# Second attention of a four-part Flamingo layer: a new order of work within a step, queries and keys turned a step sooner

## The chip, the cores and the metric

The kernel runs on one core of one Trainium2 chip. The metric is the time of one execution on the device in microseconds (us), lower is better. The core's engines are TensorE (PE in the rows, its weight loads PEld), VectorE (DVE), ScalarE (ACT), GpSimd (POOL) and SyncE (SP), which issues transfers. Each works off its own list of instructions in the order written; semaphores hold an instruction back until another engine has counted far enough.

## What is computed

The program is a layer of four parts, run one after the other: a gated cross-attention with a router, a mixture of experts, a second gated cross-attention, and a feed-forward part. The change touches the second attention only. Of the reference, that part is:

```python
def _ln(t, w, b):
    m = jnp.mean(t, axis=-1, keepdims=True)
    v = jnp.var(t, axis=-1, keepdims=True)
    return (t - m) * jax.lax.rsqrt(v + EPS) * w + b

def _attn(q, k, v):
    s = jnp.einsum('bhqd,bhkd->bhqk', q, k) * SCALE
    p = jax.nn.softmax(s, axis=-1)
    return jnp.einsum('bhqk,bhkd->bhqd', p, v)
...
k_dca = _ln(kv_dca[:, :, 0], kn_dca_w, kn_dca_b)
...
q = _ln((x @ Wq + bq).reshape(b, s1, H, HD), qn_w, qn_b)
...
k = _ln(kv[..., :HD], kn_w, kn_b)
...
ctx = ctx + DCA_WEIGHT * ctx_dca
return ctx @ Wo + bo
```

There are 16 blocks (batch entries) of 256 rows, 512 columns, and 16 heads of 32 columns. Each head attends to 240 ordinary keys and, in a softmax of its own, to 16 more ("dca"); the two results are added. The input is layer-normalized first, and the result goes through a gate onto the input.

## The kernel before

The work of the second attention is in `gated_normed_attention` (L1360). Four heads make a group, a group has two pairs of heads, so that a block has 4 groups and 8 pairs. A **step** of the program handles one pair; eight steps make a block, and 128 steps plus some at either end make the stage. The steps are written out, with no loop on the chip. A step number below is counted within a block, 0 to 7; step 7 of one block is followed by step 0 of the next.

In step u every engine does its share of several pairs at once:

- TensorE (`step` at L1703) makes the scores of pair u+1 (`scores`, L1649, written into one of two score buffers `sc`), turns the normalized probabilities of pair u-2 in two halves (`turn_p`, L1661; both halves go through one buffer, `ptb`, so that the second half waits until ScalarE has copied the first), in even steps multiplies by the values (`values`, L1671), and does projections for neighbouring blocks (`unit`, L1600). It also turns a group's normalized queries and keys (`turn_qk`, L1641).
- VectorE (`step` at L2002) takes projections out of their buffers (`take`, L1950), finds the negated maxima of the scores of pair u+1 (L2042 to L2045), inverts the sums of pair u-1 (L2033), adds the experts' rows for a block to come (`add_expert`, L1910), and works at the roots for queries and keys (`links`, L1936).
- ScalarE (`step` at L1777) takes the exponentials of pair u in two halves (`exps`, L1759), copies the turned probabilities of pair u-2 (`copy_pt`, L1770), scales the turned queries and keys into `qk` (L1793), and rounds the values' result (L1800).
- GpSimd (`step` at L1838) multiplies the probabilities of pair u-1 by the inverse sums (L1847, L1849), multiplies the queries and keys of a group by their roots ("scale", L1862), adds residuals, and gathers the experts' rows.

Projections stand in a table (`plan`, L1439 to L1468), as "early" or "late" in a step. By steps of a block: 0 has both halves of the first query tile (q0) of the next block, 1 both halves of q1, 2 the value tile v1, 3 the value tile v0, 4 both halves of the first output tile (o0) of the block before, 5 both of o1, 6 the first key tile (k0) of the block after next, 7 the second (k1) and the turn of that block's inputs (`turn_x`). A half or a key or value tile is six matmuls of 512 columns. The queries and keys of groups 0 to 3 are turned in steps 6, 0, 2 and 4, and group g is used by the scores made in the step after.

All projections and turns of queries and keys share two PSUM rooms, `pj[0]` and `pj[1]`. `ORDER` (L1484) is the cycle in which they take turns; each waits until the one two places ahead has been taken out of its room (`wait_room`, L1579, `before`, L1490).

Of the kernel before, what the change touches and what calls it, by code (L numbers as in the profile page):

```python
# [10 lines left out]
ACT = mybir.ActivationFunctionType  # L11
# [1348 lines left out]
def gated_normed_attention(nc, x_in, y_sorted, weights, slots, x_out, ctx_rows, dca_hi, dca_lo, kv_dca, gate, ln_cols, ident, raw_in, raw_out, in_hi, in_lo, after, ahead, tag):  # L1360
# [11 lines left out]
    with ExitStack() as ctx:  # L1372
# [90 lines left out]
        for g in range(GROUPS):  # L1463
            plan(2 * g - 3, "scale", g)
            plan(2 * g - 2, "qk", g)
# [18 lines left out]
        ORDER = ("q0", "qk1", "q1", "qk2", "v1", "v0", "o0", "qk3", "o1", "k0", "qk0", "k1", "x0", "x1")  # L1484
        OF = {"q0": 1, "qk1": 0, "q1": 1, "qk2": 0, "v1": 1, "v0": 1, "o0": -1, "qk3": 0, "o1": -1, "k0": 2, "qk0": 1, "k1": 2, "x0": 2, "x1": 2}
# [87 lines left out]
        def _(pe):  # L1573
# [129 lines left out]
            def step(i, u):  # L1703
                if u == -1:
                    pe.wait_ge(dca_taken, 4)
                if pair(i, u + 1):
                    scores(i, u + 1)
                past = LOOP * i + u - (B * PAIRS - 1)
                if u % 2 == 0 and pair(i, u - 4):
                    values(i, (u - 4) // 2)  # L1710
                    if past == 3:
                        for use in ("o0", "o1"):
                            last_out(i, u // PAIRS - 1, use, [GROUPS - 1])
                if past == 0:
                    turn_ahead(0)
# [8 lines left out]
                for bb, use, half in due(i, u, "early"):  # L1724
                    unit(i, bb, use, half)
                for bb, g in due(i, u, "qk"):
                    turn_qk(i, bb, g)
# [6 lines left out]
                for bb, use, half in due(i, u, "late"):  # L1734
                    unit(i, bb, use, half)
# [8 lines left out]
        def _(act):  # L1744
# [31 lines left out]

            def step(i, u):  # L1777
# [7 lines left out]
                for j in range(2):  # L1785
                    if pair(i, u):
                        exps(i, u, j)
                    if j == 1:
                        for bb, g in due(i, u, "qk"):
                            act.wait_ge(ready["qk"], GROUPS * (2 * i + bb) + g + 1)  # L1790
                            of = room(f"qk{g}")
                            for n, cols in enumerate((slice(0, S), slice(S, S + DCA), slice(S + DCA, 2 * S))):
                                l = nc.scalar.activation(qk[:, g % 2, cols], of[:, cols], ACT.Identity, bias=ln_sb[:, 2 * n + 1:2 * n + 2], scale=ln_sb[:, 2 * n:2 * n + 1])  # L1793
                            l.then_inc(taken["qk"], 1)
# [85 lines left out]
        def _(dve):  # L1880
# [121 lines left out]
            def step(i, u):  # L2002
# [7 lines left out]
                for bb, use in due(i, u, "take"):  # L2010
                    if use == "q0":
                        take(i, bb, use)
# [4 lines left out]
                for bb, in due(i, u - 1, "turn"):  # L2017
                    b = 2 * i + bb
                    for j, use in enumerate(("x0", "x1")):
                        dve.wait_ge(xt_hid, 2 * b + j + 1)  # L2020
                        low(xt_lo[:, 2 * j:2 * j + 2], room(use)[:].rearrange("p (c s) -> p c s", c=2), xt_hi[:, 2 * j:2 * j + 2]).then_inc(taken[use], 1)
                for bb, half in due(i, u, "hsum"):
# [3 lines left out]
                                    AX.X, ALU.add).then_inc(hsum_done, 1)  # L2026
                for bb, in due(i, u, "stats"):
                    statistics(i, bb)
                links(i, u, 1)
# [6 lines left out]
                links(i, u, 2)  # L2036
# [10 lines left out]
                links(i, u, 3)  # L2047
                for bb, k, t in due(i, u, "sum"):
                    add_expert(i, bb, k, t)
                if u == -8:  # L2050
                    prepare_queries()
                links(i, u, 4)
# [4 lines left out]
                for bb, use in due(i, u, "take_late"):  # L2057
                    take(i, bb, use)
                if u in (-7, -3):
                    take_dca((u + 7) // 4)  # L2060
                links(i, u, 5)
# [386 lines left out]
```

## Time and profile before

| | |
|---|---|
| median of 3 runs | 3731.57 us (3730.55 to 3732.28) |
| the profiled execution | 3731.69 us |
| its span, first to last instruction | 3729.9 us |
| TensorE busy | 3581.6 us, 96% of the span |
| VectorE, ScalarE, GpSimd busy | 59%, 49%, 41% |
| second attention, about | 2242 to 2985 us |

The profiled execution lasts 1.8 us longer than its span. Busy time of an engine is the union of its instructions' times; matmuls overlap each other, and their ends are modelled, so that a TensorE that reads as busy can still be waiting a little. The distance from the start of one instruction to the start of the next is the surer measure of what something costs on TensorE.

### The profile page before, as it was taken

The numbers are of one execution on the slowest core, as the hardware profiler recorded it, in microseconds if no ns is written. First come the engines' busy times: TensorE is split into PE (matmuls) and PEld (weight loads), VectorE is DVE, ScalarE is ACT, GpSimd is POOL, SyncE is SP. The second block draws the span as 40 slices with busy tenths as digits, with TensorE's granted clock in tenths as the row PEclk, the third lists the DMA queues.
The fourth block names the chain that finished last, engine by engine and source line by source line (L and its number), as shares of the span: only waits on it lengthen the run. The fifth ranks groups of instructions, "written<-read, shape, count | busy, mean of one in ns | idle before, by whom it ended". The sixth has DMA issues, their size and how long they took to land. (4 is left out here: it accounts for less than half of the span.)

```text
span 3729.9 us, 68005 instructions
## 1 busy us (share of the span) xinstructions
PE 3581.6 (96%) x23268; PEld 3103.4 (83%) x23268; DVE 2182.2 (59%) x5411; ACT 1822.4 (49%) x4698; POOL 1531.7 (41%) x1536
## 2 busy tenths in 40 slices
PE   7999999999999998699999997999999899999999
PEld 7999999999999997699999985666666578877777
DVE  6666666556666665566666676777777542222221
ACT  4444445544444443455555544777777632222222
POOL 3333333534444443465566644766666430000000
PEclk9999999999999999899999998999999899999999
DMA  4566665316666661666666652221221120000000
GB/s 153 177 224 222 228 224 214 126 57 218 217 217 217 217 224 51 234 240 227 239 233 240 231 189 94 67 64 60 65 64 61 40 82 23 23 23 23 23 23 23
DMA packets 227766, 520.16 MB, mean 139 GB/s; under 512 B 12273, under 2 KB 28914, under 8 KB 223474
## 3 DMA queue, kind: packets, MB, share of 16 engines
q1 hardware_dynamic: 122866, 296.36, 22.8%
q10 hardware_dynamic: 94432, 187.71, 13.6%
q0 software_dynamic: 10272, 33.63, 2.7%
q8 instruction: 104, 1.70, 0.2%
q14 instruction: 92, 0.75, 0.1%
HBM read 266.52 MB, written 251.13 MB: 139 GB/s over the span
## 5 line engine op out<-in xcount | busy, mean ns | idle before, releaser
L672 POOL TENSOR_SCALAR a_prob<-a_prob,a_rinv 128x256 f32<-128x256 f32 x512 | 471.3, 931 | 836.0 <-DVE a_rinv L855 836.0
L619 ACT ACTIVATE a_prob<-a_prob,a_low_bias 128x256 f32<-128x256 f32 x512 | 256.5, 502 | 458.6 <-DVE a_low_bias L846 458.6
L1118 PE MATMUL e_gb<-e_xt_hi,in_hi 128*128 128x256 f32 x1248 | 354.5, 284 | 5.7 <-DVE e_xt_lo L1244 5.7
L1120 PE MATMUL e_gb<-e_xt_hi,in_lo 128*128 128x256 f32 x1248 | 354.4, 284 | 0.0
L1102 POOL TENSOR_TENSOR e_act_hi<-e_act_f,e_zeros 128x256 fp32r<-128x256 f32 x156 | 234.6, 1504 | 285.3 <-DVE e_act_f L1264 273.7
L1119 PE MATMUL e_gb<-e_xt_lo,in_hi 128*128 128x256 f32 x1248 | 351.5, 282 | 0.0
L2242 ACT ACTIVATE f_h_f<-f_hb,b_sb 128x512 f32<-128x512 f32 x128 | 88.1, 688 | 478.3 <-PE f_hb L2180 414.4
L422 PE MATMUL a_pj<-a_xt,a_wq_hi 128*128 128x256 f32 x1024 | 310.2, 303 | 0.9 <-DVE a_q_lo L705 0.9
L424 PE MATMUL a_pj<-a_xt,a_wq_lo 128*128 128x256 f32 x1024 | 289.4, 283 | 0.0
L423 PE MATMUL a_pj<-a_xt,a_wq_hi 128*128 128x256 f32 x1024 | 289.0, 282 | 0.0
L705 DVE TENSOR_TENSOR a_ot_lo<-a_avb,a_ot_hi 128x256 fp32r<-128x256 f32 x256 | 108.3, 423 | 254.4 <-ACT a_ot_hi L624 254.4
L1849 POOL TENSOR_TENSOR raw_in<-raw_in,d_rinv 128x480 f32<-128x480 f32 x256 | 254.6, 1014 | 0.0
L1118 PEld LDWEIGHTS e_gb<-e_xt_hi,in_hi 128*128 128x128 f32 x1248 | 236.1, 189 | 7.8 <-issue 4.5
L1119 PEld LDWEIGHTS e_gb<-e_xt_lo,in_hi 128*128 128x128 f32 x1248 | 239.1, 192 | 1.8
L1120 PEld LDWEIGHTS e_gb<-e_xt_hi,in_lo 128*128 128x128 f32 x1248 | 235.1, 188 | 0.0
L1765 ACT ACTIVATE raw_in<-d_sc,d_nmax 128x240 f32<-128x240 f32 x512 | 233.4, 471 | 0.0
L1244 DVE TENSOR_TENSOR in_lo<-raw_in,in_hi 128x1024 fp32r<-128x1024 f32 (+1 forms) x160 | 207.4, 1299 | 41.2 <-ACT in_hi L1180 41.1
L2264 POOL TENSOR_TENSOR f_rstd<-f_var,f_power 128x4 f32<-128x4 f32 x7 | 7.0, 1007 | 504.8 <-DVE f_var L2311 504.8
L1775 ACT COPY d_pt<-d_ptb 128x512 f32<-128x512 f32 x256 | 150.9, 589 | 124.1 <-PE d_ptb L1668 123.0
L705 DVE TENSOR_TENSOR a_pt_lo<-a_ptb,a_pt_hi 128x512 fp32r<-128x512 f32 x256 | 175.3, 685 | 58.1 <-ACT a_pt_hi L613 41.2
L423 PE MATMUL a_ob<-a_wo_lo,a_ot_hi 128*128 128x512 f32 x512 | 201.1, 393 | 0.0
L424 PE MATMUL a_ob<-a_wo_hi,a_ot_lo 128*128 128x512 f32 x512 | 200.4, 391 | 0.0
(362 smaller groups left out, 11370.7 us busy)
## 6 DMA issues: line engine op xcount, KB each, us to landing
raw_in<-in_w_gate SPq DMA_DIRECT2D x39, 2048.0 KB, 7.8
x_sorted<-a_blank ACTq DMA_DIRECT2D x42, 1792.0 KB, 6.5
y_sorted<-a_blank ACTq DMA_DIRECT2D x42, 1792.0 KB, 8.5
raw_out<-in_w_out SPq DMA_DIRECT2D x39, 1024.0 KB, 5.1
e_xg<-x_sorted SPq DMA_DIRECT2D x39, 512.0 KB, 8.4
y_sorted<-e_y_sb SPq DMA_DIRECT2D x39, 512.0 KB, 2.8
xt_rows<-a_xt SPq DMA_DIRECT2D x16, 1024.0 KB, 5.1
a_xt<-xt_rows SPq DMA_DIRECT2D x16, 1024.0 KB, 5.2
```

The lines of the kernel that those rows point to most:

```text
L422: nc.tensor.matmul(out, a_hi, b_hi, start=start, stop=False)
L423: nc.tensor.matmul(out, a_hi, b_lo, start=False, stop=False)
L424: return nc.tensor.matmul(out, a_lo, b_hi, start=False, stop=stop)
L619: e = nc.scalar.activation(prob[:, u % 4, t], prob[:, u % 4, t], ACT.Exp, bias=low_bias[:, u % 2, t:t + 1], scale=-1.0, accum_out=rsum[:, ...
L672: p = nc.gpsimd.tensor_scalar(prob[:, u % 4, t], prob[:, u % 4, t], rinv[:, u % 2, t:t + 1], None, ALU.mult)
L705: return nc.vector.tensor_tensor(out, raw_in, hi.bitcast(F32), ALU.subtract)
L1102: nc.gpsimd.tensor_tensor(act_hi[:, b, h], act_f[:, h], zeros[:], ALU.add).then_inc(act_hid, 1)
L1118: nc.tensor.matmul(out, a_hi, b_hi, start=start, stop=False)
L1119: nc.tensor.matmul(out, a_hi, b_lo, start=False, stop=False)
L1120: return nc.tensor.matmul(out, a_lo, b_hi, start=False, stop=stop)
L1765: e = nc.scalar.activation(p[:, j, t, DCA:], s[:, j, t * S + DCA:(t + 1) * S], ACT.Exp, bias=nmax[:, n % 2, 1, 2 * j + t:2 * j + t + 1], a ...
L1849: T(p[:, j, :, DCA:], p[:, j, :, DCA:], r[:, 1, 2 * j:2 * j + 2].unsqueeze(2).to_broadcast([P, 2, S - DCA]), ALU.mult).then_inc(p_done, 1)
```

## The change

No instruction is added or dropped. What changes is where they stand, in three engines, in the table, and in the cycle of rooms. The core of the diff:

```diff
         for g in range(GROUPS):
-            plan(2 * g - 3, "scale", g)
-            plan(2 * g - 2, "qk", g)
+            plan(2 * g - 4 if g else -3, "scale", g)
+            plan(2 * g - 3 if g else -2, "qk", g)
...
-        ORDER = ("q0", "qk1", "q1", "qk2", "v1", "v0", "o0", "qk3", "o1", "k0", "qk0", "k1", "x0", "x1")
+        ORDER = ("q0", "q1", "qk2", "v1", "v0", "qk3", "o0", "o1", "k0", "qk0", "k1", "qk1", "x0", "x1")
...
+                if u % 2:
+                    early()
+                    if past == 0:
+                        turn_ahead(0)
+                else:
+                    if pair(i, u + 1):
+                        scores(i, u + 1)
+                    turned_qk()
                 if pair(i, u - 2):
                     turn_p(i, u - 2, 0)
...
+                if u % 2:
+                    turned_qk()
+                    if pair(i, u + 1):
+                        scores(i, u + 1)
+                else:
+                    if pair(i, u - 4):
+                        values(i, (u - 4) // 2)
...
+                    early()
+                late()
                 if pair(i, u - 2):
                     turn_p(i, u - 2, 1)
...
+                if pair(i, u):
+                    exps(i, u, 0)
+                if u % 2 == 0:
+                    queries_and_keys(i, u)
                     if pair(i, u - 2):
-                        copy_pt(i, u - 2, j)
-                    if j == 0 and u % 2 == 0 and pair(i, u - 4):
+                        copy_pt(i, u - 2, 0)
+                    if pair(i, u - 4):
                         g = (u - 4) // 2
...
+                    if pair(i, u):
+                        exps(i, u, 1)
+                else:
+                    if pair(i, u):
+                        exps(i, u, 1)
+                    if pair(i, u - 2):
+                        copy_pt(i, u - 2, 0)
+                    queries_and_keys(i, u)
+                if pair(i, u - 2):
+                    copy_pt(i, u - 2, 1)
```

Groups 1, 2 and 3 are now scaled by GpSimd and turned by TensorE one step sooner, in steps 7, 1 and 3; group 0 stays in step 6. On VectorE (not shown in the diff) the inverse of the sums comes ahead of the taking of q0 and k1 and of the turned inputs, and the maxima of the scores come behind the experts' sums and the root links, at the end of the step.

**TensorE, from the first key tile (k0) to the turn of the inputs, steps 6 and 7.** In these rows `d_ctx` marks a key tile, L1668 is a half of the probabilities' turn, L1646 the turn of queries and keys, L1657 the scores, L1638 the turn of the inputs. Before, from the last matmul of k0 to the first of k1:

```order
L1577 MATMUL d_pj<-in_hi,d_ctx 128x512
L1646 MATMUL d_pj<-ident,raw_in 128x128 x4
L1668 MATMUL d_ptb<-ident,raw_in 128x128 x4
L1657 MATMUL d_sc<-d_qk 128x256 x4
L1668 MATMUL d_ptb<-ident,raw_in 128x128 x4
L1575 MATMUL d_pj<-in_hi,d_ctx 128x512
```

With the change, k0 and k1 first:

```order
L1577 MATMUL d_pj<-in_hi,d_ctx 128x512
L1668 MATMUL d_ptb<-ident,raw_in 128x128 x4
L1575 MATMUL d_pj<-in_hi,d_ctx 128x512
L1576 MATMUL d_pj<-in_lo,d_ctx 128x512
L1577 MATMUL d_pj<-in_hi,d_ctx 128x512
```

and then from the last matmul of k1:

```order
L1577 MATMUL d_pj<-in_hi,d_ctx 128x512
L1668 MATMUL d_ptb<-ident,raw_in 128x128 x4
L1646 MATMUL d_pj<-ident,raw_in 128x128 x4
L1657 MATMUL d_sc<-d_qk 128x256 x4
L1668 MATMUL d_ptb<-ident,raw_in 128x128 x4
L1638 MATMUL d_pj<-ident,d_x 128x128 x8
L1657 MATMUL d_sc<-d_qk 128x256 x4
```

The scores that stood between k0 and k1 now come after k1, and the turn of queries and keys right ahead of those scores is that of the next group, not of the group that they use.

**ScalarE, step 7.** L1763 and L1765 (L1771 and L1773) are the exponentials, L1775 (L1783) the copies of the two halves, L1790 queries and keys, L1804 (L1824) the turned inputs. Before:

```order
L1763 ACTIVATE raw_in<-raw_in 128x4x16
L1765 ACTIVATE raw_in,d_rsum<-d_sc,d_nmax 128x240 x2
L1775 COPY d_pt<-d_ptb 128x512
L1765 ACTIVATE raw_in,d_rsum<-d_sc,d_nmax 128x240 x2
L1775 COPY d_pt<-d_ptb 128x512
L1804 CAST d_xt_hi<-d_pj 128x512 x2
```

With the change:

```order
L1771 ACTIVATE raw_in<-raw_in 128x4x16
L1773 ACTIVATE raw_in,d_rsum<-d_sc,d_nmax 128x240 x4
L1783 COPY d_pt<-d_ptb 128x512
L1790 ACTIVATE d_qk<-d_pj,d_ln_sb 128x256
L1790 ACTIVATE d_qk<-d_pj,d_ln_sb 128x16
L1790 ACTIVATE d_qk<-d_pj,d_ln_sb 128x240
L1783 COPY d_pt<-d_ptb 128x512
L1824 CAST d_xt_hi<-d_pj 128x512 x2
```

Both halves of the exponentials now come ahead of both copies, and queries and keys stand between the copies.

**VectorE, step 3.** L1965 (L1985) takes the values v1, L2016 (L2033) sums the 16 extra keys, L2025 (L2037) sums squares, L2033 (L2046) inverts, L1512 to L1520 are root links, L1917 (L1937) adds an expert's rows, L2042 to L2045 (L2071 to L2074) find the maxima. Before, from the taking of v1:

```order
L1965 TENSOR_TENSOR d_v<-d_pj,raw_out 128x512
L2016 TENSOR_REDUCE d_rsum<-raw_in 128x4
L2025 TENSOR_REDUCE d_hsum<-d_sq 128x32
L2033 RECIPROCAL d_rinv<-d_rsum 128x8
L1512 TENSOR_SCALAR d_hroot<-d_hsum 128x64
L2042 TENSOR_REDUCE d_nmax<-d_sc 128x4
L2043 TENSOR_REDUCE d_nmax<-d_sc 128x4
L2045 TENSOR_TENSOR raw_in<-d_sc,d_nmax 128x4x16
L1514 TENSOR_SCALAR d_hrstd<-d_hroot 128x64
L1917 SCALAR_TENSOR_TENSOR d_x<-d_y_sb,weights,d_x 128x512
```

With the change:

```order
L1985 TENSOR_TENSOR d_v<-d_pj,raw_out 128x512
L2033 TENSOR_REDUCE d_rsum<-raw_in 128x4
L2037 TENSOR_REDUCE d_hsum<-d_sq 128x32
L1512 TENSOR_SCALAR d_hroot<-d_hsum 128x64
L2046 RECIPROCAL d_rinv<-d_rsum 128x8
L1514 TENSOR_SCALAR d_hrstd<-d_hroot 128x64
L1937 SCALAR_TENSOR_TENSOR d_x<-d_y_sb,weights,d_x 128x512
L1516 TENSOR_TENSOR d_hroot<-d_hrstd 128x64
L1518 TENSOR_TENSOR d_hroot<-d_hroot 128x64
L2071 TENSOR_REDUCE d_nmax<-d_sc 128x4
L2072 TENSOR_REDUCE d_nmax<-d_sc 128x4
L2074 TENSOR_TENSOR raw_in<-d_sc,d_nmax 128x4x16
```

The three instructions for the maxima moved from ahead of the links and the experts' sum to behind them.

## Rows read from the trace of the kernel before

**Rows 1.** Windows: length, then PE, PEld, DVE, ACT, POOL busy (x), clock, DMA, GB/s

```profile
2330.00:2882.00 552.00, 530.82 (x3746) 380.60 (x3744) 418.54 (x975) 433.28 (x1405) 381.69 (x468) 1.00 0.21 64
...
2914.00:2948.00 34.00, 26.59 (x158) 16.25 (x156) 19.16 (x48) 23.91 (x77) 19.53 (x24) 0.69 0.11 39
...
2280.00:2330.00 50.00, 41.91 (x242) 29.16 (x241) 34.98 (x81) 33.31 (x107) 30.51 (x36) 0.86 0.22 69
```

**Rows 2.** Timeline of TensorE over one block: start, us, what ran, idle before

```profile
2622.78 1.13 PE L1657 MATMUL d_sc<-d_qk 32*128 32x256 f32 x8 [0.92 <-ACT d_qk L1793]
...
2625.50 0.40 PE L1577 MATMUL d_pj<-in_hi,d_ctx 128*128 128x512 f32 x1
2625.74 0.60 PE L1668 MATMUL d_ptb<-ident,raw_in 128*128 128x128 f32 x4
...
2631.23 0.60 PE L1646 MATMUL d_pj<-ident,raw_in 128*128 128x128 f32 x4
2631.66 0.60 PE L1668 MATMUL d_ptb<-ident,raw_in 128*128 128x128 f32 x4
...
2641.03 0.60 PE L1646 MATMUL d_pj<-ident,raw_in 128*128 128x128 f32 x4
2642.07 0.63 PE L1668 MATMUL d_ptb<-ident,raw_in 128*128 128x128 f32 x4 [0.44 <-ACT d_pt L1775]
2642.46 0.47 PE L1575 MATMUL d_pj<-in_hi,d_ctx 128*128 128x512 f32 x1
...
2644.30 1.13 PE L1657 MATMUL d_sc<-d_qk 32*128 32x256 f32 x8 [0.20 <-ACT d_qk L1793]
...
2647.79 1.13 PE L1657 MATMUL d_sc<-d_qk 32*128 32x256 f32 x8
...
2655.18 0.66 PE L1668 MATMUL d_ptb<-ident,raw_in 128*128 128x128 f32 x4
2655.89 0.51 PE L1575 MATMUL d_pj<-in_hi,d_ot_hi 128*128 128x512 f32 x1
...
2663.71 0.60 PE L1668 MATMUL d_ptb<-ident,raw_in 128*128 128x128 f32 x4
2665.23 1.13 PE L1657 MATMUL d_sc<-d_qk 32*128 32x256 f32 x8 [0.92 <-ACT d_qk L1793]
```

**Rows 3.** TensorE's groups by line and shape, thirteen blocks from 2330 to 2882 us

```profile
L1668 PE MATMUL d_ptb<-ident,raw_in 128*128 128x128 f32 x832 | 130.9, 280 | 5.7 <-ACT d_pt L1775 5.7
L1657 PE MATMUL d_sc<-d_qk 32*128 32x256 f32 x832 | 117.8, 400 | 14.5 <-ACT d_qk L1793 14.5
```

**Rows 4.** Timeline of ScalarE over one step

```profile
2640.33 0.24 ACT L1763 ACTIVATE raw_in<-raw_in 128x64 f32<-128x64 f32 x1
...
2641.35 0.58 ACT L1775 COPY d_pt<-d_ptb 128x512 f32<-128x512 f32 x1
2641.82 0.39 ACT L1800 CAST d_ot_hi<-d_avb 128x256 fp32r<-128x256 f32 x1
2642.08 0.49 ACT L1765 ACTIVATE raw_in<-d_sc,d_nmax 128x240 f32<-128x240 f32 x1
...
2642.96 1.29 ACT L1793 ACTIVATE d_qk<-d_pj,d_ln_sb 128x256 f32<-128x256 f32 x3
2644.09 0.63 ACT L1775 COPY d_pt<-d_ptb 128x512 f32<-128x512 f32 x1
```

**Rows 5.** Timeline of VectorE: the second half of the keys is taken

```profile
2625.93 0.69 DVE L1963 TENSOR_TENSOR raw_in<-d_pj,raw_out 128x512 f32<-128x512 f32 x1 [0.56 <-PE d_pj L1577]
```

**Rows 6.** One line of VectorE, 2330 to 2882 us: min, median, max in ns

```profile
L1917 DVE SCALAR_TENSOR_TENSOR d_x<-d_y_sb,weights,d_x x52: 735/1067/1585, 2351.3 to 2874.1; 128x512 f32<-128x512 f32 x52
```

**Rows 7.** Timeline of TensorE in the last block

```profile
2931.89 1.13 PE L1657 MATMUL d_sc<-d_qk 32*128 32x256 f32 x8 [1.34 <-ACT d_qk L1793]
...
2943.38 1.64 PE L1657 MATMUL d_sc<-d_qk 32*128 32x256 f32 x8 [1.60 <-ACT d_qk L1793]
```

**Rows 8.** Timeline of TensorE in the first block

```profile
2279.83 0.66 PE L1646 MATMUL d_pj<-ident,raw_in 128*128 128x128 f32 x4 [2.12 <-POOL raw_in L1862]
```

More of the change, by code:

```diff
@@ L1705, in step @@
                     pe.wait_ge(dca_taken, 4)
-                if pair(i, u + 1):
-                    scores(i, u + 1)
                 past = LOOP * i + u - (B * PAIRS - 1)
[L1709 to L1715, printed above, removed]
+                early = lambda: [unit(i, bb, use, half) for bb, use, half in due(i, u, "early")]
+                late = lambda: [unit(i, bb, use, half) for bb, use, half in due(i, u, "late")]
+                turned_qk = lambda: [turn_qk(i, bb, g) for bb, g in due(i, u, "qk")]
+                if u % 2:
[6 more added lines that the diff above has]
+                    turned_qk()
                 if pair(i, u - 2):
@@ L1723, in step @@
                     last_out(i, u // PAIRS - 1, "o0", [2])
[L1724 to L1727, printed above, removed]
+                if u % 2:
[5 more added lines that the diff above has]
+                        values(i, (u - 4) // 2)
+                        if past == 3:
+                            for use in ("o0", "o1"):
+                                last_out(i, u // PAIRS - 1, use, [GROUPS - 1])
+                    early()
+                late()
                 if pair(i, u - 2):
@@ L1775, in copy_pt, with queries_and_keys @@
                 nc.scalar.copy(pt[:, n // 2 % 2, 2 * (n % 2) + j], ptb[:].rearrange("p (k s) -> p k s", k=2)).then_inc(pt_done, 1)
+            def queries_and_keys(i, u):
+                for bb, g in due(i, u, "qk"):
+                    act.wait_ge(ready["qk"], GROUPS * (2 * i + bb) + g + 1)
+                    of = room(f"qk{g}")
+                    for n, cols in enumerate((slice(0, S), slice(S, S + DCA), slice(S + DCA, 2 * S))):
+                        l = nc.scalar.activation(qk[:, g % 2, cols], of[:, cols], ACT.Identity, bias=ln_sb[:, 2 * n + 1:2 * n + 2], scale=ln_sb[:, 2 * n:2 * n + 1])
+                    l.then_inc(taken["qk"], 1)
             def step(i, u):
@@ L2009, in step @@
                 links(i, u, 0)
-                for bb, use in due(i, u, "take"):
-                    if use == "q0":
-                        take(i, bb, use)
                 if pair(i, u - 1):
@@ L2016, in step @@
                     V.tensor_reduce(rsum[:, n % 4, 0], prob[:, n % 4, :, :, 0:DCA].rearrange("p h t s -> p (h t) s"), AX.X, ALU.add).then_inc(d_summed, 1)
[L2017 to L2021, printed above, removed]
                 for bb, half in due(i, u, "hsum"):
@@ L2035, in step @@
                     aggregate(i, bb)
-                links(i, u, 2)
+                for bb, use in due(i, u, "take_late"):
+                    take(i, bb, use)
+                links(i, u, 3)
+                for bb, in due(i, u - 1, "turn"):
+                    b = 2 * i + bb
+                    for j, use in enumerate(("x0", "x1")):
+                        dve.wait_ge(xt_hid, 2 * b + j + 1)
+                        low(xt_lo[:, 2 * j:2 * j + 2], room(use)[:].rearrange("p (c s) -> p c s", c=2), xt_hi[:, 2 * j:2 * j + 2]).then_inc(taken[use], 1)
+                for bb, use in due(i, u, "take"):
+                    if use == "q0":
+                        take(i, bb, use)
+                for bb, k, t in due(i, u, "sum"):
+                    add_expert(i, bb, k, t)
+                if u == -8:
+                    prepare_queries()
+                links(i, u, 4)
+                links(i, u, 5)
                 if pair(i, u + 1):
```

26 lines of the change are left out of this document (3 added, 23 removed).

## The prediction

> **What bounds the kernel now.** I read the windows first. Over thirteen blocks, 2330 to 2882 us, TensorE is busy for 530.82 of 552 us at a granted clock of 1.00, its level of 2.4 GHz; VectorE has 418.54, ScalarE 433.28, GpSimd 381.69 [rows 1]. So a block costs TensorE's own work plus TensorE's waits, and the reader is to look for what stands between its instructions. The timeline of one block shows it, by distances from start to start [rows 2]. A block lasts 42.45 us (scores at 2622.78 and again at 2665.23). A turn of four is followed after 0.43 us if nothing holds it up (2631.23 to 2631.66). Against that:
>
> - Step 6: from the second turn at 2663.71 to the scores at 2665.23 are 1.52 us. The row names ScalarE's queries and keys. Wait: 1.09.
> - Step 2: from the turn of queries and keys at 2641.03 to the second turn of probabilities at 2642.07 are 1.04; the row names ScalarE's copy of the first half. Wait: 0.61. At the end of that step the scores at 2644.30 carry another 0.20 for queries and keys.
> - Step 5: from the first turn at 2655.18 to the matmul of o1 are 0.71, where such a turn takes 0.39 (2642.07 to 2642.46). By the cycle of rooms o1 waits for VectorE to take o0. Wait: 0.32.
>
> Together 2.22 us of 42.45. The groups over all thirteen blocks agree: 14.5 us ahead of scores is 1.12 a block, the 0.92 and 0.20 that the rows mark, and 5.7 ahead of turns is 0.44 a block, the marked part of the 0.61 [rows 3].
>
> **The change, part by part.** No instruction is added, so TensorE's own work stays at 42.45 - 2.22 = 40.23 us a block. Every term is what happens to a wait.
>
> 1. Queries and keys a step sooner. Group g is turned two odd steps ahead of its scores instead of in the step before them. ScalarE needs 1.13 us for the three parts (2642.96 to 2644.09) [rows 4]; a whole pair of steps covers that. Gone: 1.09 + 0.20. GpSimd has to scale a step sooner, behind its multiplications; it works 381.69 of 552 us [rows 1], 13 us a block are free, and I cost the move at nothing (if not, see rival D). VectorE's root links keep their steps, and nothing else feeds this scaling.
> 2. In even steps values and projections now stand between the two turns, and the turn of queries and keys no longer does in step 2. The first copy has all of that time. Gone: 0.61.
> 3. In the new cycle o1 waits for the room of qk3, which ScalarE empties a step sooner, not for VectorE's take of o0. Gone: 0.32.
> 4. New: k1 follows k0 with one turn between them, and both use the room that VectorE must empty first. The take starts 0.43 after the start of a tile's last matmul (2625.50 to 2625.93), lasts 0.69 [rows 2, 5], and TensorE goes on 0.14 after a releasing instruction (the copy that starts at 2641.35 for 0.58 and the turn at 2642.07) [rows 2, 4]: 1.26. A turn starts 0.24 after that last matmul (2625.74) and lasts 0.39: 0.63. Wait: 1.26 - 0.63 = 0.63. Before, the scores and a turn of the next step covered it. It can't shrink while VectorE's take lasts as long; a late VectorE, whose step 6 ends with the low part of the values, could double it.
> 5. New: ScalarE's odd step does both exponentials (1.02 and 0.88), a copy 0.47, queries and keys 1.13, a copy 0.47 [rows 4], together 3.97 us. TensorE's shortest step is 3, 3.49 us (2644.30 to 2647.79) [rows 2], now with a turn of 0.43 more: 3.92. Its next turn waits for the last copy: 3.97 - 3.92, and up to 0.2 with the latency of 0.14. I take 0.13.
> 6. VectorE's maxima come last in its step, behind sums and root links. What waits for them is ScalarE's exponentials, and behind the maxima of step 3 stands the take of v0, for which o0 waits in step 4. An expert's sum takes 0.735 to 1.585 us, median 1.067 [rows 6]. I bound the price by nothing and by the whole difference of 0.85 once a block, and take nothing, since VectorE works 32.2 us a block (418.54 / 13) [rows 1] and would have some 9 us of 41 free to catch up. The Trainium skill, page SBUF — State Buffer, section "SBUF: two separate sides", says that VectorE and GpSimd share a pair of ports under an exclusive lock, held for a whole instruction, by a VectorE instruction with two operands in SBUF or by one of GpSimd. By it each sum that meets a multiplication of GpSimd is a long one, and the saving would be less by 0.85 x 13.76 = 11.7 us, which is part of rival B. The spread of 0.735 to 1.585 agrees with that rule, but names no moment.
>
> A block then goes from 42.45 to 42.45 - 2.22 + 0.63 + 0.13 = 40.99: 1.46 less. From 2330, where the second block begins, to 2914, where the projections run out, are 584 / 42.45 = 13.76 blocks: **-20.1 us**.
>
> The last block has nearly no projections. Two steps take 11.49 us (2931.89 to 2943.38), of which 1.60 are the wait for queries and keys [rows 7], at a granted clock of 0.69 [rows 1], a mixture of the two levels. Below that lies ScalarE's own work for two steps, 2.63 + 0.47 + 3.97 = 7.07 (the even step is both exponentials, cast 0.26, two copies) [rows 4]. I take the middle, 9.3, since neither end has its reason alone: 2.2 less for each of three pairs, **-6.6 us**, ends 0 and -13.3. The Trainium skill, TensorE: Matmul & The Clock Gate, section "What's actually happening", says that half clock is the default and activity lifts it. The 0.69 agrees. By it the shorter waits would bring the clock up and the term towards -13.3.
>
> The first block gets a price and a gain. In step -2 the turn of queries and keys, which started only at 2279.83 after 2.12 us of waiting for GpSimd [rows 8], now stands ahead of k0 instead of behind it, so that k0's six matmuls no longer fill the wait: 1.6 us (2642.46 to 2644.30 less 0.20) [rows 2], twice that at 1.2 GHz; the clock of that stretch is 0.86 [rows 1]. Its steps 3 to 6, before outputs are due, are as light as the last block's, and give back 2.2 for each pair; I count a little over one pair. **-1 us**, ends +3 (half clock, nothing given back) and -5 (three pairs).
>
> Sum: 3731.69 - 20.1 - 6.6 - 1.0 = 3704.0: **3704 us**. The sum is made against the profiled execution, 3731.69, which lies 0.12 over the median.
>
> **The rivals.**
>
> - A, the forecast: 3704, by the ends of its own terms 3693 to 3715. For it: TensorE is the only engine near its limit [rows 1]. Against it: item 5 is tight, and items 1 and 6 rest on free time that is an average over a block.
> - B, about half of it: VectorE comes to k0 late, because its step 6 ends with an instruction that waits for ScalarE, and k1 waits 0.63 us more: 8.7 us in 13.76 blocks, 3713. With the 0.85 of item 6 as well, 11.7 more, 3724. For it: VectorE's order puts long work ahead of what TensorE waits for.
> - C, more: no new wait shows and the last block falls to ScalarE's 7.07. 2.22 x 13.76 = 30.5, 13.3 and 1: 3687.
> - D, it does not do what it says: GpSimd's scaling is late by the step that it was moved, the turn of queries and keys holds up TensorE instead of the scores, and only the 0.61 and 0.32 go: 0.93 - 0.76 = 0.17 a block, 2.3 us, 3729. Against it: GpSimd's 13 free us.
> - E, slower: VectorE sets the pace. All that ScalarE does for pair u+1 waits for the maxima, in odd steps both copies stand behind both exponentials, and TensorE's second turn waits for the first copy, so that each microsecond by which VectorE overruns a step is one of TensorE. It decides where VectorE's steps 3 to 6, with the four sums and the root links, outlast TensorE's by over 1.46 us a block. With all four sums 0.85 longer, 3.4, a block is 1.9 slower: 13.76 x 1.9 = +26, less 7.6 at both ends: 3750. Against it: VectorE has 418.54 of 552, a quarter free [rows 1].
>
> **How the numbers follow.** A 0.64, B 0.14, C 0.08, D 0.07, E 0.07. A measurement of this kernel can tell about 0.2%, 7.5 us, from no change. A, B and C lie below 3724: faster 0.86; D is the same, 0.07; E slower, 0.07. The likeliest is A, 3704 us. The range for 8 in 10 takes in A, B and C, 3687 to 3721; D, E and the outer end of B are left out.
>
> **What would show it.** In the profile after: a block of about 41.0 us from scores to scores; no idle time named for queries and keys ahead of scores in full blocks; about 0.6 us ahead of k1, named for VectorE's take of the keys; pairs of steps of about 9 us in the last block. I am wrong if scores still wait for queries and keys, if turns of queries and keys wait for GpSimd, or if the second turn waits for copies in every odd step.

## The result and the profile after

The changed kernel takes **3713.89 us** (median of 5 runs, 3712.45 to 3716.14) against 3731.69 (5 runs of the kernel before beside it, 3730.55 to 3732.65): ratio 0.9953, 95% interval 0.9938 to 0.9967. It is faster by 17.8 us, where 27.7 were forecast; the range of 3687 to 3721 holds it. The profiled execution took 3714.87, with a span of 3713.1, which is 16.8 us less than the span before.

Windows of the profile after, over the same three stretches as [rows 1]: length, then PE, PEld, DVE, ACT and POOL busy (x), granted clock, DMA share, GB/s.

```profile
2331.00:2871.90 540.90, 536.40 (x3745) 388.88 (x3745) 418.67 (x977) 426.11 (x1405) 399.14 (x467) 1.00 0.21 66
2903.00:2932.00 29.00, 22.25 (x163) 13.97 (x164) 17.73 (x44) 26.17 (x85) 19.47 (x24) 0.86 0.16 55
2280.00:2331.00 51.00, 43.30 (x252) 30.57 (x252) 36.57 (x82) 34.32 (x110) 33.02 (x37) 0.87 0.21 68
```

The first row is thirteen blocks, from the scores behind a block's turn of x to the same place: 540.9 us, 41.61 a block, where 551.9 and 42.45 stood before. A block is 0.85 shorter; 1.46 were forecast. TensorE's idle time nearly vanished, 552 - 530.82 = 21.2 us before and 4.5 now, yet its busy time grew from 530.82 to 536.40 with the same instructions at the same clock. That growth is the question of this study.

TensorE's groups over those thirteen blocks, as in [rows 3], with the values and the first matmuls of k0 and k1: line, operation, tile, shape, count | busy us, mean ns | idle before, releaser.

```profile
L1668 PE MATMUL d_ptb<-ident,raw_in 128*128 128x128 f32 x832 | 128.3, 277 | 0.0
L1657 PE MATMUL d_sc<-d_qk 32*128 32x256 f32 x832 | 117.8, 400 | 0.0
L1682 PE MATMUL d_avb<-d_pt,d_v 128*32 128x256 f32 x832 | 55.7, 385 | 0.0
L1575 PE MATMUL d_pj<-in_hi,d_ctx 128*128 128x512 f32 x104 | 46.2, 444 | 4.5 <-DVE raw_in L1983 4.5
```

The waits of scores and turns, 14.5 and 5.7 us in [rows 3], are 0.0. One wait is new: 4.5 / 13 = 0.35 a block ahead of k1, named for VectorE's take of the keys.

TensorE's timeline over parts of one block (start, us, what ran, idle before), to be held against [rows 2]:

```profile
2600.72 1.13 PE L1657 MATMUL d_sc<-d_qk 32*128 32x256 f32 x8
2601.78 0.66 PE L1668 MATMUL d_ptb<-ident,raw_in 128*128 128x128 f32 x4
2602.37 1.07 PE L1682 MATMUL d_avb<-d_pt,d_v 128*32 128x256 f32 x16
2603.37 0.49 PE L1575 MATMUL d_pj<-in_hi,d_ot_hi 128*128 128x512 f32 x1
...
2616.09 0.40 PE L1577 MATMUL d_pj<-in_hi,d_ctx 128*128 128x512 f32 x1
2616.33 0.60 PE L1668 MATMUL d_ptb<-ident,raw_in 128*128 128x128 f32 x4
2617.27 0.50 PE L1575 MATMUL d_pj<-in_hi,d_ctx 128*128 128x512 f32 x1 [0.35 <-DVE raw_in L1983]
...
2619.20 0.60 PE L1646 MATMUL d_pj<-ident,raw_in 128*128 128x128 f32 x4
2619.73 1.13 PE L1657 MATMUL d_sc<-d_qk 32*128 32x256 f32 x8
...
2637.87 0.60 PE L1668 MATMUL d_ptb<-ident,raw_in 128*128 128x128 f32 x4
2638.22 0.48 PE L1575 MATMUL d_pj<-in_hi,d_ctx 128*128 128x512 f32 x1
```

Three readings. First, k1 starts 0.94 behind the start of the turn ahead of it, where such a turn takes 0.35 (2637.87 to 2638.22): a wait of 0.59. VectorE's row shows why: the take starts 0.44 behind k0's last matmul (2616.09 to 2616.53) and lasts 0.69.

```profile
2616.53 0.69 DVE L1983 TENSOR_TENSOR raw_in<-d_pj,raw_out 128x512 f32<-128x512 f32 x1 [0.57 <-PE d_pj L1577]
```

Second, no row of the even steps carries idle time. Third, a turn is followed by values after 0.59 (2601.78 to 2602.37) and by scores after 0.53 (2619.20 to 2619.73), by a projection after 0.35. The profile names nothing that those 0.18 to 0.24 wait for. The kernel before had such a turn too, with no wait named: this one is followed by the scores at 2647.79 of [rows 2], after 0.53.

```profile
2647.26 0.60 PE L1668 MATMUL d_ptb<-ident,raw_in 128*128 128x128 f32 x4
```

Per block 41.61 - 0.59 = 41.02 are TensorE's own time now, 0.79 more than the 40.23 that the prediction kept fixed.

In the last block, TensorE's timeline has the scores of every second step, and two waits of the third pair:

```profile
2902.98 1.13 PE L1657 MATMUL d_sc<-d_qk 32*128 32x256 f32 x8
...
2912.16 1.13 PE L1657 MATMUL d_sc<-d_qk 32*128 32x256 f32 x8
...
2920.95 1.13 PE L1657 MATMUL d_sc<-d_qk 32*128 32x256 f32 x8
...
2925.77 0.66 PE L1668 MATMUL d_ptb<-ident,raw_in 128*128 128x128 f32 x4 [1.51 <-POOL raw_in L1869]
2927.72 1.12 PE L1646 MATMUL d_pj<-ident,raw_in 128*128 128x128 f32 x4 [1.29 <-POOL raw_in L1882]
```

The next such scores start at 2931.82. So the pairs of steps take 9.18, 8.79 and 10.87 us, where 11.49 stood in [rows 7]. In the third pair TensorE waits for GpSimd's multiplications and scaling. The clock of that stretch rose from 0.69 to 0.86.

### The profile page after: what moved, and what is told of

The parts are those of the page before. It is cut to its first block and busy times, and to the rows that moved or that the text cites. A ratio compares the mean times of both kernels' runs of the same rounds, so it can differ in the third digit from the quotient of the medians.

```text
span 3713.1 us, 68008 instructions
## 1 busy us (share of the span) xinstructions
PE 3582.2 (96%) x23268; PEld 3110.1 (84%) x23268; DVE 2182.1 (59%) x5411; ACT 1814.4 (49%) x4698; POOL 1549.3 (42%) x1536
## 5 line engine op out<-in xcount | busy, mean ns | idle before, releaser
L1773 ACT ACTIVATE raw_in<-d_sc,d_nmax 128x240 f32<-128x240 f32 x512 | 231.4, 470 | 0.0
L1783 ACT COPY d_pt<-d_ptb 128x512 f32<-128x512 f32 x256 | 152.3, 595 | 125.0 <-PE d_ptb L1668 125.0
```

The source lines that it names most:

```text
L1773: e = nc.scalar.activation(p[:, j, t, DCA:], s[:, j, t * S + DCA:(t + 1) * S], ACT.Exp, bias=nmax[:, n % 2, 1, 2 * j + t:2 * j + t + 1], a ...
```

## The experiments

Two theories for the 0.79 a block were stated first: SHAPES, that scores (32 rows of the array) and values (32 columns) cost more behind a turn (the whole array) than behind each other, whatever the data do; and DATA, that the order made waits for data that no row names. The table has every run but bench, whose time includes its own cycles. "Block" is the mean of the thirteen blocks, "first" the time from this attention's first matmul to the scores of step 0 of the second block (those that follow the turn of x), "last" that from the end of the thirteen blocks to the first turns for the feed-forward; times as in the profiled execution of each.

| kernel | median us | ratio to before, 95% | block | first | last |
|---|---|---|---|---|---|
| before | 3731.69 | | 42.45 | 87.3 | 84.6 |
| the change | 3713.89 | 0.9953 (0.9938 to 0.9967) | 41.61 | 87.9 | 77.7 |
| plan_only | 3738.46 | 1.0019 (1.0010 to 1.0028) | 43.25 | 91.5 | 76.2 |
| plan_v1_early | 3722.77 | 0.9978 (0.9969 to 0.9987) | 42.48 | 87.9 | 78.4 |
| order_only | 3748.39 | 1.0036 (1.0022 to 1.0049) | 44.27 | 85.4 | 79.9 |
| values_first | 3709.85 | 0.9940 (0.9926 to 0.9954) | 41.16 | 87.6 | 77.3 |
| k0_first | 3699.24 | 0.9921 (0.9907 to 0.9934) | 40.65 | 86.4 | 76.9 |
| vector_old | 3771.82 | 1.0108 (1.0093 to 1.0124) | 45.41 | 94.4 | 80.5 |
| k1_late | 3767.72 | 1.0088 (1.0073 to 1.0104) | 44.98 | 94.8 | 80.8 |
| scalar_old | 3720.15 | 0.9971 (0.9960 to 0.9981) | 42.22 | 86.9 | 77.1 |
| maxima_first | 3719.85 | 0.9969 (0.9958 to 0.9980) | 42.26 | 86.1 | 76.8 |
| best | 3699.89 | 0.9917 (0.9903 to 0.9930) | 40.44 | 83.8 | 82.3 |
| best_last | 3697.12 | 0.9905 (0.9889 to 0.9922) | 40.44 | 86.9 | 79.1 |

**plan_only.** The kernel before with these lines of the change, and its new cycle of rooms:

```diff
-            plan(2 * g - 3, "scale", g)
-            plan(2 * g - 2, "qk", g)
+            plan(2 * g - 4 if g else -3, "scale", g)
+            plan(2 * g - 3 if g else -2, "qk", g)
```

> The kernel before with the new plan alone: queries and keys scaled and turned a step sooner, the cycle of rooms that belongs to it, and every engine's order within a step as before. Both theories: the waits of scores for queries and keys (1.09 + 0.20 a block) and of o1 for o0's take (0.32) go, and k1 waits for nothing, since the turn of queries and keys, a turn, scores and a turn stand between k0 and k1. In step 2 the two turns of probabilities now follow one another directly, so that the wait for the first copy grows from 0.61 to about 1.04. Block 42.45 - 1.61 + 0.43 = 41.27. Theory SHAPES (the 0.78 us a block that the change lost lie in the new neighbours of scores and values on TensorE): nothing is lost beside that, 41.3 a block, 13.76 x 1.18 = 16 us, and 3 to 6 at the last block: 3709 to 3713. Theory DATA (the 0.78 are waits for data, since queries and keys come a step sooner and load ScalarE's odd steps): they show here as well, 42.0 a block, 3720.

It came out slower than before. Part of that was a misreading: the plan doesn't move group 0, whose turn stays in step -2, so that the 1.09 behind it stay. The turn of the first probabilities of step 2 is now followed at once by the second one, which waits:

```profile
2609.10 0.66 PE L1668 MATMUL d_ptb<-ident,raw_in 128*128 128x128 f32 x4
2610.64 0.63 PE L1668 MATMUL d_ptb<-ident,raw_in 128*128 128x128 f32 x4 [0.88 <-POOL raw_in L1849]
```

They start 1.54 apart; in the kernel before, a turn behind values is followed by another turn after 0.49 (2640.54 to 2641.03), so that about the 1.04 that was expected is the wait. The row names GpSimd, but ScalarE's copy of the first half ends at 2610.49, only 0.15 ahead of the second turn, and that turn needs it. The rest are about 0.4 ahead of the values of step 4 and some 0.6 around x's turns. The plan alone gains nothing: it moves queries and keys into ScalarE's odd steps, and the rows for the values of step 4 and for x's turns name ScalarE.

**plan_v1_early** covers that one place:

```diff
-(-6, None, ("v1", 0))
+(-6, ("v1", 0), None)
```

> As the new plan alone, with the six matmuls of v1 ahead of the second turn of step 2 instead of behind it, so that they cover the first copy. SHAPES: all of 2.22 us of waits go and nothing comes in their place, 40.2 to 40.5 a block, 13.76 x 2.1 = 29 us, and 3 to 6 at the last block: about 3698, faster than the change. DATA: 41.0 to 41.2 a block, 3706 to 3710.

The wait of step 2 is gone and a block is 0.77 shorter than plan_only's; the others stay. Against pairs that wait for nothing they are 0.99 (a turn that scores follow after 1.52, bare 0.53) and 0.28 ahead of scores, 0.57 at x's turns, and 0.40 ahead of the values of step 4, which the timeline shows:

```profile
2606.01 1.13 PE L1657 MATMUL d_sc<-d_qk 32*128 32x256 f32 x8
2607.47 1.07 PE L1682 MATMUL d_avb<-d_pt,d_v 128*32 128x256 f32 x16 [0.33 <-ACT d_pt L1775]
```

Both theories had left these waits out, so the time decides nothing. But 42.48 less 2.24 is 40.24: with the plan and the old order TensorE's own time is the 40.23 of before, and the 0.79 belong to the order.

**order_only.** The changed kernel with the old two lines of plan and a cycle of rooms that fits them.

> The changed kernel with the old plan (queries and keys scaled and turned in the even step ahead of their scores), in a cycle of rooms that belongs to it; orders within a step as changed. In this cycle k1 waits for queries and keys, not for the take of k0, so the 0.59 go. The scores stand behind a projection and a turn of the odd step, so that queries and keys are in time. SHAPES: TensorE's work stays at 41.0 a block, nothing waits but k0 or x1 for a few tenths: 41.0 to 41.3, 13.76 x 1.3 = 18 us and some 3 to 5 at the last block, 3707 to 3711. DATA: with queries and keys no longer in ScalarE's odd step the 0.78 go, 40.2 to 40.5, about 3698.

Both theories missed: 44.27 a block. In this order the turn of queries and keys stands at the head of the even step, and without the earlier plan GpSimd's scaling, and ScalarE behind it, are not ready:

```profile
2613.54 1.13 PE L1657 MATMUL d_sc<-d_qk 32*128 32x256 f32 x8
2615.60 1.12 PE L1646 MATMUL d_pj<-ident,raw_in 128*128 128x128 f32 x4 [0.92 <-POOL raw_in L1882]
```

The clock adds to it: the first of the thirteen blocks, at a granted clock of 1.00, takes 42.81, the others, at 0.96, 44.4. So even without the clock's part neither the plan nor the order is a gain alone; together they are one.

**values_first.** The changed kernel with one block of lines moved in TensorE's even step:

```diff
                     turned_qk()
+                    if pair(i, u - 4):
+                        values(i, (u - 4) // 2)
...
                 if pair(i, u - 2):
                     turn_p(i, u - 2, 0)
...
                 else:
-                    if pair(i, u - 4):
-                        values(i, (u - 4) // 2)
...
                     early()
```

> The changed kernel with one thing undone on TensorE: in even steps the values stand ahead of the first turn, behind the scores (or the turn of queries and keys), as before the change. SHAPES: values follow scores in 3 of 4 even steps and no turn, which saves about 0.17 at each and costs nothing where a turn follows values: block 41.60 - 0.5 to -0.7 = 40.9 to 41.1, 7 to 10 us: 3704 to 3707. DATA: the values wait for the same copy as the turn behind them, so nothing changes or the wait comes 0.1 to 0.4 a step sooner: 41.6 to 42.4, 3714 to 3725.

A block is 0.45 shorter. In the change the turn ahead of the values takes 0.59; here scores, values and turn start at 2620.40, 2621.46 and 2622.46 and the projection at 2622.88, so that the turn takes 0.42 and the values still 1.00. That is SHAPES' amount, 0.17 and a little more at each of three steps; step 6 gives 0.14 back, where the turn of queries and keys now waits 0.2 for GpSimd's scaling. That wait was not expected, so that block and median come out just above what SHAPES gave; DATA's 41.6 or more is excluded.

**bench.** Behind the attention, TensorE alone on data that has long been there, twelve times each:

```diff
+            for form in ((Q, T), (Q, S_), (Q, V_), (Q, T, V_), (Q, T, S_), (Q, V_, T), (Q, S_, T), (Q, S_, V_), (Q, S_, V_, T), (Q, S_, T, V_), (Q, T, W, V_), (Q, T, W, S_)):
+                for _ in range(12):
+                    for f in form:
+                        f()
```

> The changed kernel, and behind its second attention cycles on TensorE alone, twelve of each, on data that has long been there: a half projection of six matmuls (Q), a turn of four (T), the eight matmuls of the scores of a pair as the trace counts them (S), values (V), in the orders QT, QS, QV, QTV, QTS, QVT, QST, QSV, QSVT, QSTV, and QTV and QTS with waits that are long met ahead of V and S. Their results go nowhere. SHAPES: from the start of a turn to the next start 0.53 to 0.59 ahead of scores and values and 0.35 to 0.41 ahead of a projection, also here where nothing can be waited for; QSTV is longer than QSVT by 0.1 to 0.2. DATA: 0.35 to 0.43 for a turn whatever follows, QSTV and QSVT alike within 0.03.

A cycle with values behind scores, and one with the turn between them, from the timeline of TensorE:

```profile
3262.05 0.48 PE L1575 MATMUL d_pj<-in_hi,d_xt_hi 128*128 128x512 f32 x1
...
3263.63 1.13 PE L1767 MATMUL d_sc<-d_qk 32*128 32x256 f32 x8
3264.69 1.07 PE L1772 MATMUL d_avb<-d_pt,d_v 128*32 128x256 f32 x16
3265.70 0.66 PE L1761 MATMUL d_ptb<-ident,raw_in 128*128 128x128 f32 x4
3266.11 0.48 PE L1575 MATMUL d_pj<-in_hi,d_xt_hi 128*128 128x512 f32 x1
...
3317.63 1.13 PE L1767 MATMUL d_sc<-d_qk 32*128 32x256 f32 x8
3318.70 0.66 PE L1761 MATMUL d_ptb<-ident,raw_in 128*128 128x128 f32 x4
3319.28 1.07 PE L1772 MATMUL d_avb<-d_pt,d_v 128*32 128x256 f32 x16
3320.28 0.50 PE L1575 MATMUL d_pj<-in_hi,d_xt_hi 128*128 128x512 f32 x1
...
3341.78 0.60 PE L1761 MATMUL d_ptb<-ident,raw_in 128*128 128x128 f32 x4
3342.31 1.07 PE L1772 MATMUL d_avb<-d_pt,d_v 128*32 128x256 f32 x16
```

The same instructions take 4.06 us in the one order (3262.05 to 3266.11) and 4.24 in the other (the cycle from 3316.04 to 3320.28). A turn ahead of values takes 0.58, or 0.53 behind a projection, without and with a wait that was long met (the last two rows are of that form); ahead of a projection 0.41 or 0.35. DATA falls: nothing can be waited for here. The cycles differ by one further entry from the whole array into values, at 0.18. The change makes TensorE enter the scores or the values from the whole array twelve times a block (8 scores, 4 values, each alone), where before four of the values stood right behind scores and it was eight times. Four more at 0.18 are 0.72 of the 0.79; summed over all neighbours in the thirteen blocks, turns cost about 1.4 more and projections and x's turns about 0.6 less. The Trainium skill, page TensorEngine Tiling (Array Packing), section "Key Properties", states that a change of the tiling mode, unlike one of tile, drains TensorE. The 0.18 us agree with that as a price; that a drain is what they pay for no run shows by itself. Nor can the runs tell whether going from scores to values is such a change, as scores take 1.06 ahead of values and of a turn alike.

**k0_first.** As values_first, but in step 6 the values stand between k0 and k1's turn; VectorE takes k0 at once, and ScalarE casts those values later:

```diff
-                    if pair(i, u - 4):
+                    if u % PAIRS != 6 and pair(i, u - 4):
                         values(i, (u - 4) // 2)
...
                     early()
+                    if u % PAIRS == 6 and pair(i, u - 4):
+                        values(i, (u - 4) // 2)
```

> The changed kernel with values ahead of the first turn, as in the run of that name, but in step 6 the values stand behind k0, so that they cover VectorE's take of k0 ahead of k1. VectorE takes k0 in step 6 ahead of the values' low part, ScalarE casts the values of step 6 behind its second exponentials. SHAPES and the wait for the take as the price named in the prediction (0.63, measured 0.59): step 6 goes from 5.68 us with k1's wait to 4.9 to 5.1, a block from 41.18 to 40.4 to 40.6, 13.76 x 0.7 = 9 us less: 3699 to 3702. If k1's wait is not the room's but VectorE's or ScalarE's lateness as a whole, it comes back at another place (x0, or the second turn), and the time stays at 3708 to 3712.

The time is as expected, the block a little above. TensorE's timeline from the values to k1 has no wait any more, and a block is 0.51 shorter than in values_first.

```profile
2606.68 1.07 PE L1682 MATMUL d_avb<-d_pt,d_v 128*32 128x256 f32 x16
2607.68 0.66 PE L1668 MATMUL d_ptb<-ident,raw_in 128*128 128x128 f32 x4
2608.09 0.48 PE L1575 MATMUL d_pj<-in_hi,d_ctx 128*128 128x512 f32 x1
```

**vector_old, k1_late, maxima_first** ask what VectorE's order is for. The first undoes all of it, the second the place of one line, the third puts the maxima ahead of the sums and last root links.

```diff
-                for bb, use in due(i, u, "take_late"):
-                    take(i, bb, use)
                 links(i, u, 3)
...
                 if u in (-7, -3):
                     take_dca((u + 7) // 4)
+                for bb, use in due(i, u, "take_late"):
+                    take(i, bb, use)
```

(The diff is of k1_late.)

> The changed kernel with VectorE's order within a step as before, all else as changed. If item 6 of the prediction costs nothing and gains nothing, 3714. The theory that VectorE's new order is needed: the take of k1 then stands behind the maxima of step 7, which wait for scores that stand behind the turn of queries and keys; x0 needs the room of k1, so the turns of x0 wait for about 1 us a block, 41.60 to 42.6, 13.76 us: 3725 to 3730. The theory that the maxima behind the sums cost (item 6, up to 0.85 a block): up to 12 us faster, 3702.

> The changed kernel with one place of VectorE's order undone: the take of k1 stands behind the maxima of step 7 again. With VectorE's whole old order a block was 44.04, of which 1.79 were a wait between the first turn of x's step and x0, which needs the room of k1, 0.55 ahead of the turn of queries and keys in step 6, and 0.11 ahead of o0. If the take's place is the cause of the first, a block is 43.2 to 43.5, and the time about 3738; if the cause is the split of the lows or the root links, 3714 to 3718.

> The changed kernel with item 6 of the prediction alone undone: VectorE's maxima stand ahead of the sums and the last root links of the step, behind the take of q0. If late maxima cost nothing, as the prediction has it, 3714 and a block of 41.60. If they cost up to 0.85 a block, 3702 to 3712. If the sums, being later now, hold up VectorE's next takes (k0, o0, o1), TensorE waits longer ahead of what needs those rooms: 3715 to 3722.

The one line accounts for most of vector_old. In k1_late the take of k1 stands behind maxima that wait for scores, and x's turn needs k1's room:

```profile
2600.62 0.66 PE L1668 MATMUL d_ptb<-ident,raw_in 128*128 128x128 f32 x4
2602.91 1.06 PE L1638 MATMUL d_pj<-ident,d_x 128*128 128x128 f32 x8 [1.62 <-DVE raw_in L1983]
...
2606.03 1.94 PE L1682 MATMUL d_avb<-d_pt,d_v 128*32 128x256 f32 x16
```

The wait was named and priced rightly, and the clock was left out. A block is 3.37 longer than the change's on average; the wait is 1.80 of that (2.29 from the turn's start to x0's, where the change has 0.49), and every block has it. The rest is the clock: behind the wait shown the values take 1.94 us, not 1.07, at half clock, and the mean granted clock is 0.96 over 2340 to 2860 us, 1.00 in the change. Two blocks of k1_late, in the windows of [rows 1], one without a fall of the clock and one with the lowest:

```profile
2427.13:2470.55 43.42, 41.45 (x289) 29.91 (x288) 32.26 (x75) 32.87 (x109) 30.78 (x37) 1.00 0.20 62
2648.83:2695.37 46.54, 44.57 (x289) 31.53 (x288) 32.34 (x75) 33.08 (x109) 30.76 (x37) 0.93 0.19 59
```

At a clock of 1.00 a block is 43.42, within the 43.2 to 43.5 expected. Why the clock falls behind this wait in some blocks and not in others stays open. In maxima_first the sums come later and delay the take of o1, and the turn of queries and keys waits 0.61 for it. Late maxima don't cost here; early ones do, 0.65 a block.

**scalar_old** undoes one swap of ScalarE's odd steps:

```diff
-                    if pair(i, u):
-                        exps(i, u, 1)
                     if pair(i, u - 2):
                         copy_pt(i, u - 2, 0)
+                    if pair(i, u):
+                        exps(i, u, 1)
                     queries_and_keys(i, u)
```

> The changed kernel with one swap undone on ScalarE: in odd steps the copy of the first turned half stands ahead of the second exponentials, as before. The copy waits for a turn that TensorE now does behind k1, q1 or o1 (in step 3 behind v0, no; there it stands first), so that the exponentials, queries and keys and the second copy all come later by up to 1.3 us in steps 1, 5 and 7. If ScalarE's odd step is as tight as item 5 has it (3.97 of 3.92), TensorE's next turn waits 0.3 to 1 in three steps of a block: 42.5 to 44, 3726 to 3745. If ScalarE has slack, 3714.

The loss is 0.61 a block, between the two cases, in two places: x1 waits 0.4 for queries and keys, which stand behind the late exponentials, and one first turn of probabilities waits 0.2. ScalarE's odd step has a little slack, not much, and the swap is worth 6 us.

**best and best_last** look for a faster version: the turn of queries and keys of step 6 goes behind the first turn of probabilities (and behind k0 in the first block); best_last also puts the values behind the first turn in steps without projections.

> As k0_first, with the turn of queries and keys of step 6 behind the first turn of probabilities, and in step -2 of the first block behind k0. In k0_first that turn waits 0.2 us a block for GpSimd's scaling (1.26 from scores to it, 1.06 without a wait); a turn of probabilities ahead of it covers that: 13.76 x 0.2 = 2.8 us. In the first block the six matmuls of k0 fill the wait for GpSimd again: the loss of that place, 1.5 to 3 us, comes back. Together 3693 to 3696; if the wait for GpSimd goes over to TensorE's next turn or to ScalarE, 3699.

> As the run named best, with the values behind the first turn in even steps that have no projection (the first and the last block), as in the change itself. In best the last part, from the second scores behind the last turn of x to the turns for the feed-forward, took 82.3 us, at a granted clock of 0.50 for thirty of them, where the change took 77.7 and k0_first 76.9 (0.72 to 1.00); that gave back the 0.2 a block and the 2.6 us that best had won before. Theory STALLS (the first turn and the second one wait 1.4 us apart there, and idle time in the last block brings the clock down): the values between them fill the wait, the last part takes 77 to 78, the time is 3694 to 3696. Theory CHANCE (where the clock falls in the last block does not hang on this): 80 to 83 again, 3698 to 3700.

The 0.2 a block came, and in best 2.6 us of the first block; yet best is no faster than k0_first, because its last block ran 5.4 us longer. The windows of that stretch, ten and twenty us of k0_first and then of best:

```profile
2886.80:2896.80 10.00, 7.28 (x64) 4.89 (x63) 5.30 (x15) 9.16 (x30) 6.62 (x9) 1.00 0.13 52
2896.80:2916.80 20.00, 15.91 (x100) 9.75 (x100) 11.80 (x32) 15.09 (x52) 13.43 (x16) 0.74 0.16 54
```

```profile
2881.70:2891.70 10.00, 8.07 (x59) 5.28 (x58) 3.60 (x12) 8.70 (x29) 6.45 (x9) 0.85 0.13 52
2891.70:2911.70 20.00, 17.70 (x88) 10.37 (x87) 12.36 (x30) 12.53 (x42) 9.96 (x13) 0.50 0.17 54
```

On TensorE this stretch of best differs from k0_first's in one place, the step 6 with which these windows begin: the first turn stands ahead of the turn of queries and keys, and the second turn waits 0.92 for ScalarE's copy, 0.48 in k0_first. Then the clock differs: 0.50, the lower level, all through those twenty us. Best_last has 79.1 there, between the two theories, and its profiled execution (3700.81) is the slowest of its four; its median of 3697.12 isn't clearly below k0_first's 3699.24, measured on another chip. What brings the clock down there stays open.

## Why the prediction came out as it did

The direction and most of the waits held; the term that failed is one for which no row shows a wait.

- **Items 1 to 3, 2.22 us of waits a block.** Gone, all of them: 0.0 idle ahead of scores and turns. For group 0 the prediction gave the wrong reason: its turn isn't a step sooner, it goes to the front of step 6, by the order.
- **Item 4, k1 behind k0's take.** Forecast 0.63, measured 0.59, named as forecast; k0_first shows that it is only this take.
- **Item 5, ScalarE's odd step.** Forecast 0.13, measured 0: no turn waits for a copy in full blocks.
- **Item 6, late maxima.** Forecast 0, measured 0; maxima_first shows that the reverse costs 0.65. The long sums that were weighed as its price didn't appear: they became shorter, from 1067 ns median to 750.
- **"TensorE's own work stays at 40.23 us a block".** This step failed. It measured 41.02, because the same instructions have other neighbours. The prediction held 0.43 us against the turn ahead of scores in step 6, where the block that it read has such a turn at 0.53 (2647.26 to 2647.79); that wait was 0.99, not 1.09, and a price that hangs on the neighbour stood in the trace of before. Twelve entries into scores and values in place of eight took back 0.79 of the 1.63 that 2.22 less the new wait of 0.59 had freed. With it the steady term is 0.85 x 13.76 = -11.7, not -20.1.
- **The last block.** Forecast -6.6 between 0 and -13.3. The stretch went from 84.6 to 77.7; 0.76 of a block at 0.85 of that belongs to the steady term, which leaves -6.3. Pairs of 9.18 and 8.79 stand against the 9.3 assumed; the third, 10.87, waits for GpSimd, at its turn of queries and keys too, which was one of the signs of being wrong. That the total came so near the middle of the range is partly luck: in best the same stretch took 82.3, twenty us of it at a clock of 0.50. The Trainium skill, TensorE: Matmul & The Clock Gate, section "What's actually happening", has activity lift the clock; by that it would rise with shorter waits. It rose from 0.69 to 0.86 here, but with the 0.50 in best, no run shows that the shorter waits were the cause.
- **The first block.** Forecast -1, measured +0.6 (87.3 to 87.9). The turn of queries and keys waits 3.66 us for GpSimd with k0 now behind it, 2.12 before [rows 8], the same sign of being wrong; in full blocks no such turn waits. Best, with k0 ahead of it again, took 83.8.

The sum: -11.7 - 6.3 + 0.6 = -17.4, and 0.6 more outside this attention gives the 16.8 of the two spans. The likeliest case was too good by 9.9 us. The failed step alone is 0.79 x 13.76 = 10.9; items 4 and 5 came out 0.17 a block better, which gave 2.3 back. Rival B gave 3713 by another mechanism, a late take of k0, that didn't happen: its number was right by luck and its reason wrong. Rival D's wait, a turn of queries and keys held up by GpSimd's scaling, shows in full blocks where the order stands without the plan (order_only). Rival E, VectorE's work outlasting TensorE's, shows in no run: vector_old is slower still than E's 3750, but mostly by the place of one take and by the clock.

## What to carry to other kernels

Where one engine is nearly always busy, taking its waits away by reordering is not free: count, before and after, how often matmuls on a part of the array follow matmuls on the whole, and price each from a pair in the trace that waits for nothing and has the same neighbour behind it. Keep such matmuls side by side, here values behind scores, and put what remains where it covers a wait: that was worth about another 14 us, 3713.89 to 3699.24. Test the parts of a schedule alone before calling any of them the gain: here the plan and the order each lose, and one line's place on VectorE is worth 54 us, nearly half of it through the clock.

## What the runs showed of the hardware

- Behind a projection, a turn costs 0.35 us ahead of a projection and 0.43 ahead of another turn in the full blocks, and 0.53 ahead of matmuls on 32 rows or 32 columns, there and in bench on data that was ready; no row names the difference as idle time, and TensorE reads as busy through it.
- In k1_late a wait on TensorE, 1.62 us of it marked as idle, was followed by matmuls at half clock in some blocks (values 1.94 us in place of 1.07) and not in others (43.42 us a block at a clock of 1.00). Over thirteen blocks this wait, 1.80 by the starts, cost 3.37 a block.
- VectorE's sums and GpSimd's first multiplication changed places as the slow one. Between the order before and the changed one, over thirteen blocks, the sums went from [rows 6] to a median of 750 ns, while the longest of GpSimd's small multiplications rose from 310 to 855:

```profile
L1937 DVE SCALAR_TENSOR_TENSOR d_x<-d_y_sb,weights,d_x x52: 698/750/855, 2349.2 to 2862.1; 128x512 f32<-128x512 f32 x52
```

```profile
L1867 POOL TENSOR_TENSOR raw_in<-raw_in,d_rinv x104: 285/304/855, 2332.1 to 2868.4; 128x64 f32<-128x64 f32 x104
```

Maxima_first, which moves the sums and last root links back behind the maxima, brings it back: there the sums are long and no small multiplication is.

```profile
L1937 DVE SCALAR_TENSOR_TENSOR d_x<-d_y_sb,weights,d_x x52: 743/1403/1515, 2349.3 to 2869.8; 128x512 f32<-128x512 f32 x52
L1867 POOL TENSOR_TENSOR raw_in<-raw_in,d_rinv x103: 292/293/307, 2336.8 to 2874.3; 128x64 f32<-128x64 f32 x103
```

This fits the exclusive lock that the prediction cited from the Trainium skill (SBUF — State Buffer, section "SBUF: two separate sides"): whichever comes second would be the longer one. No run separates the lock from other causes of the same swap.
